# Two heads to a maximum, one bank to an exponential, and the causal mask in 64-row pieces

## The diff under test

The six banks of `PA` and `PB` become one tensor. The maxima now use two buffers of two banks: two heads of a unit lie side by side, and one `tensor_reduce` takes both maxima. The scores for the exponentials use two single banks, one head each, and ScalarE writes one head per instruction. VectorE no longer adds the mask: TensorE adds it into both kinds of scores, by matmuls of a constant operand of 64 rows, two pieces of 64 columns for each head, issued alternately for the two kinds. The constants come by one DMA into the end of `W2`, which the experts no longer need then; the tiles of the old mask go.

```diff
...
-        PA = [psum("PA0", [128, 512]), psum("PA1", [128, 512])]
-        PB = [psum("PB0", [128, 1024]), psum("PB1", [128, 1024])]
+        PS = psum("PS", [128, 6 * 512])
+
+        def banks(first, n):
+            return PS[:, first * 512:(first + n) * 512]
+        PA = [banks(0, 1), banks(1, 1)]
+        PB = [banks(2, 2), banks(4, 2)]
+        PAIR_A = [banks(0, 2), banks(2, 2)]
+        ONE_B = [banks(4, 1), banks(5, 1)]
         PV = psum("PV", [128, 512])
         PM = psum("PM", [128, 512])
...
+        CAUSAL_ROWS = W2[:, NE * HB * D - 3 * 128:]
+        CAUSAL = CAUSAL_ROWS.bitcast(BF16).rearrange("p (k c n) -> p k c n", k=3, c=2)
...
-            MASKED = W1[:, 0:2 * T].rearrange("p (c t) -> p c t", c=2)
-            mask_w = W1[:, 2 * T:3 * T]
...
-                    pe.wait_ge(S["p_ready"], (b * UNITS + u + 1) * 2)
+                    pe.wait_ge(S["p_ready"], (b * UNITS + u + 1) * HG)
...
                 def score_t(b, bi, u, half, j):
 
                     g, t = divmod(u, NT)
-                    n = b * UNITS * 2 + u * 2 + half
                     h = g * HG + half * 2 + j
                     if half == 0 and j == 1 and t == 0:
                         pe.wait_ge(m_loaded[g], (b + 1) * 16 * M_DMAS)
-                    if j == 1 and not (isinstance(b, int) and b == 0 and u == 0):
-                        pe.wait_ge(S["p_ready"], n - 1)
+                    if not (isinstance(b, int) and b == 0 and u == 0 and half == 0):
+                        pe.wait_ge(S["p_ready"], (b * UNITS + u) * HG + half * 2 - j)
                     r = rows_of(h % 2, 0, ROWS)
-                    m = pe.matmul(PB[half][:, j * 512 + q0(t):j * 512 + T],
-                                  KO[r, bi % 2, keys_at(h), t * 128:(t + 1) * 128], QO[r, bi % 2, h // 2, q0(t):T],
-                                  start=True, stop=not causal)
-                    if causal and j == 0:
-                        for k in range(2):
-                            at = k * 512 + q0(t)
-                            m = pe.matmul(PB[half][:, at:at + 128], mask_b[:, :], ident_b[:, :],
-                                          start=False, stop=True)
-                    if j == 0:
-                        m.then_inc(S["b_full"], 1)
+                    return pe.matmul(ONE_B[j][:, q0(t):T],
+                                     KO[r, bi % 2, keys_at(h), t * 128:(t + 1) * 128], QO[r, bi % 2, h // 2, q0(t):T],
+                                     start=True, stop=not causal)
+
+                def mask_t(u, half, j, piece):
+
+                    g, t = divmod(u, NT)
+                    r = rows_of(j, 0, TILE_ROWS)
+                    at = piece * TILE_ROWS
+                    first = q0(t) + at
+                    return pe.matmul(ONE_B[j][:, first:first + TILE_ROWS], CAUSAL[r, 1, piece, :],
+                                     CAUSAL[r, 0, piece, at:at + TILE_ROWS], start=False, stop=piece == 1)
 
                 def score(b, bi, u, j):
 
@@ -442,30 +447,49 @@
                     g, t = divmod(u, NT)
                     h, i = g * HG + j, NT - 1 - t
                     n = b * UNITS * NT + u * NT + j
-                    if isinstance(b, int) and b == 0 and u == 0 and j == 0:
+                    first = isinstance(b, int) and b == 0 and u == 0
+                    if first and j == 0:
                         pe.wait_ge(filled, fills)
+                        if causal:
+                            pe.wait_ge(masks, 16)
                     if j == 0 and t == 0:
                         pe.wait_ge(qk_loaded[g], (b + 1) * 16 * QK_DMAS)
-                    if not (isinstance(b, int) and b == 0 and u == 0 and j < 2):
-                        pe.wait_ge(S["a_free"], n - 1)
+                    if j % 2 == 0 and not first:
+                        pe.wait_ge(S["a_free"], n - 2)
                     r = rows_of(h % 2, 0, TERM_ROWS)
-                    m = pe.matmul(PA[j % 2][:, 0:keys(i)], QO[r, bi % 2, h // 2, i * 128:(i + 1) * 128],
-                                  KO[r, bi % 2, keys_at(h), 0:keys(i)], start=True, stop=True)
-                    m.then_inc(S["a_full"], 1)
+                    at = j % 2 * 512
+                    return pe.matmul(PAIR_A[j // 2][:, at:at + keys(i)], QO[r, bi % 2, h // 2, i * 128:(i + 1) * 128],
+                                     KO[r, bi % 2, keys_at(h), 0:keys(i)], start=True, stop=not causal)
+
+                def mask(u, j, piece):
+
+                    g, t = divmod(u, NT)
+                    i = NT - 1 - t
+                    r = rows_of(j % 2, 0, TILE_ROWS)
+                    at = piece * TILE_ROWS
+                    first = j % 2 * 512 + i * 128 + at
+                    return pe.matmul(PAIR_A[j // 2][:, first:first + TILE_ROWS], CAUSAL[r, 2, piece, :],
+                                     CAUSAL[r, 0, piece, at:at + TILE_ROWS], start=False, stop=piece == 1)
 
                 def unit(b, bi, u):
                     st = stages(bi)
                     ahead = score_unit(b, bi, u)
 
                     for half in range(2):
-                        if ahead:
-                            score(*ahead, 2 * half)
-                        if "attend" in st:
-                            score_t(b, bi, u, half, 1)
-                        if ahead:
-                            score(*ahead, 2 * half + 1)
-                        if "attend" in st:
-                            score_t(b, bi, u, half, 0)
+                        for j in range(2):
+                            if ahead:
+                                a = score(*ahead, 2 * half + j)
+                            if "attend" in st:
+                                t = score_t(b, bi, u, half, 1 - j)
+                            for piece in range(2 if causal else 0):
+                                if ahead:
+                                    a = mask(ahead[2], 2 * half + j, piece)
+                                if "attend" in st:
+                                    t = mask_t(u, half, 1 - j, piece)
+                            if ahead:
+                                a.then_inc(S["a_full"], 1)
+                            if "attend" in st:
+                                t.then_inc(S["b_full"], 1)
...
                     for half in (0, 1):
                         if "attend" in st:
-                            n = b * UNITS * 2 + u * 2 + half
-                            act.wait_ge(S["b_full"], n + 1)
                             if half == 0 and not (isinstance(b, int) and b == 0 and u < 4):
                                 act.wait_ge(S["pv_done"], b * UNITS + u - 3)
-                            nc.scalar.activation(
-                                P[:, u % 4, 2 * half:2 * half + 2, q0(t):T],
-                                PB[half][:, :].rearrange("p (j s) -> p j s", j=2)[:, :, q0(t):T],
-                                ACT.Exp).then_inc(S["p_ready"], 1)
+                            for j in (1, 0):
+                                act.wait_ge(S["b_full"], (b * UNITS + u) * HG + half * 2 + 2 - j)
+                                nc.scalar.activation(P[:, u % 4, 2 * half + j, q0(t):T], ONE_B[j][:, q0(t):T],
+                                                     ACT.Exp).then_inc(S["p_ready"], 1)
...
                 def maximum(b, bi, u, j):
                     g, t = divmod(u, NT)
                     i = NT - 1 - t
+                    if j % 2 == 0:
+                        return
                     v.wait_ge(S["a_full"], b * UNITS * NT + u * NT + j + 1)
-                    at = j % 2 * 2 + j // 2
-                    mx = MX[:, bi % 2, g, i, at:at + 1]
-                    if causal:
-                        nc.vector.memset(carry[:, j % 2:j % 2 + 1], 0.0)
-                        ins = nc.vector.tensor_tensor_reduce(
-                            out=MASKED[:, j % 2, 0:keys(i)], in0=PA[j % 2][:, 0:keys(i)],
-                            in1=mask_w[:, T - keys(i):T], scale=1.0, scalar=-3e38, op0=ALU.add, op1=ALU.max,
-                            accum_out=mx)
-                    else:
-                        ins = nc.vector.tensor_reduce(mx, PA[j % 2][:, 0:keys(i)], AX.X, ALU.max)
-                    ins.then_inc(S["a_free"], 1)
+                    nc.vector.tensor_reduce(
+                        MX[:, bi % 2, g, i, :].rearrange("p (r k) -> p r k", r=2)[:, :, j // 2],
+                        PAIR_A[j // 2].rearrange("p (r s) -> p r s", r=2)[:, :, 0:keys(i)], AX.X, ALU.max
+                    ).then_inc(S["a_free"], 2)
...
-                        sp.wait_ge(S["b_full"], (b * UNITS + (g + 1) * NT) * 2)
+                        sp.wait_ge(S["b_full"], (b * UNITS + (g + 1) * NT) * HG)
...
-                nc.vector.memset(W1[:, 2 * T:3 * T - 128], 0.0).then_inc(masks, 1)
-                nc.vector.tensor_copy(W1[:, 3 * T - 128:3 * T], w("mask")).then_inc(masks, 1)
                 clear_values(v, CLEARED)
-                v.wait_ge(masks, 2)
...
```

(21 more changed lines are left out.)

## The computation

```python
# first attention, per head; scale = 128 ** 0.25
q = (x @ Wq.T) / scale; k = (x @ Wk.T) / scale; v = x @ Wv.T
out = softmax(q @ k.T) @ v
# second attention, per head; q and k are rotated, 4 heads share one k and v
scores = q @ k.T / sqrt(8) + triu(ones((s, s)), 1) * -1e9
out = softmax(scores) @ v
x = x + layernorm(attention(layernorm(x)))
```

## The kernel as it stood

| | before |
|---|---|
| median of 3 runs | 1433.46 us (1430.16 to 1436.06) |
| the profiled execution's own time | 1425.3 us |
| its span in the profile | 1423.5 us |
| busy: TensorE, VectorE, ScalarE, GpSimd | 1189.8, 1138.8, 876.3, 649.1 us |
| mean granted TensorE clock | 0.926 of full speed |

### One profiled run, no edit

The page is one execution under the profiler, slowest core; times in us unless marked ns, Lnnn a source line. Parts: engine busy times, 40 slices in busy tenths (PEclk is TensorE's granted clock), DMA queues, the critical chain, the costliest instruction groups (busy, mean ns, idle before and its releaser), DMA issues. The chain is left out here.

```text
span 1423.5 us, 24447 instructions
## 1 busy us (share of the span) xinstructions
PE 1189.8 (84%) x7410; PEld 599.0 (42%) x7410; DVE 1138.8 (80%) x3621; ACT 876.3 (62%) x1244; POOL 649.1 (46%) x802
## 2 busy tenths in 40 slices
PE   2878898898887859899999998849888888889864
PEld 0112222222222347677787777512333333333343
DVE  4768888888888887899999998956776666767667
ACT  1157677777776766688888887504555455555642
POOL 2412433443422684455565557733445355342345
PEclk9989999999999769999999999956999999999977
DMA  4232112112110001111111111111111111110001
GB/s 136 75 135 64 38 36 63 41 33 69 44 26 2 2 2 52 34 51 44 44 48 48 44 44 38 44 49 35 46 30 25 48 33 31 37 38 14 3 8 52
DMA packets 59379, 60.67 MB, mean 43 GB/s; under 512 B 12280, under 2 KB 49784, under 8 KB 59000
## 3 DMA queue, kind: packets, MB, share of 16 engines
q1 hardware_dynamic: 59272, 59.37, 14.9%
HBM read 46.34 MB, written 12.45 MB: 41 GB/s over the span
## 5 line engine op out<-in xcount | busy, mean ns | idle before, releaser
L517 ACT ACTIVATE arena<-PB 128x1024 f32<-128x1024 f32 (+3 forms) x512 | 441.3, 864 | 316.2 <-PE PB L434 180.3
L452 PE MATMUL PA<-ops 48*128 48x512 bf16 (+3 forms) x1024 | 329.3, 371 | 78.3 <-DVE MX L617 41.1
L617 DVE TENSOR_REDUCE MX<-PA 128x1 f32<-128x512 f32 x512 | 329.4, 680 | 78.1 <-PE PA L452 76.2
L612 DVE CUSTOM_DVE_ANT_0 W<-PA,W 128x256 f32<-128x256 f32 (+3 forms) x512 | 235.9, 485 | 123.8 <-issue 122.6
L428 PE MATMUL PB<-ops 50*128 50x512 bf16 (+3 forms) x1024 | 304.5, 363 | 23.9 <-DMA ops<-MT 22.8
L452 PEld LDWEIGHTS PA<-ops 48*128 48x128 bf16 x1024 | 82.9, 94 | 400.2 <-DVE MX L617 207.5
L414 PE MATMUL PV<-arena,VO 128*32 128x512 f32 (+3 forms) x2048 | 246.6, 555 | 5.4 <-ACT arena L517 5.3
L1064 DVE TENSOR_TENSOR HL<-arena,HH 128x512 fp32r<-128x512 f32 x256 | 231.5, 937 | 1.3 <-ACT HH L1268 1.2
L1264 ACT ACTIVATE arena<-PB,W 128x512 f32<-128x512 f32 x256 | 177.1, 692 | 74.2 <-DVE HL L1064 44.4
L1268 ACT ACTIVATE HH<-PB,W 128x512 fp32r<-128x512 f32 x256 | 177.2, 692 | 0.0
L543 POOL TENSOR_TENSOR MS<-zero,MX 128x16 bf16<-128x16 f32 x64 | 13.7, 214 | 339.7 <-DVE MX L617 203.9
(11 more groups left out here) (163 smaller groups left out, 1810.5 us busy)
## 6 DMA issues: line engine op xcount, KB each, us to landing
G<-gates SPq DMA_DIRECT2D x64, 256.0 KB, 3.3
scratch_q<-SPL SPq DMA_DIRECT2D x48, 128.0 KB, 2.3
ops<-scratch_q SPq DMA_DIRECT2D x128, 48.0 KB
ops<-scratch_q SPq DMA_DIRECT2D x128, 32.0 KB
ops<-MT SPq DMA_DIRECT2D x256, 2.0 KB
W<-w_dram SPq DMA_DIRECT2D x2, 2048.0 KB, 10.5
scratch_k<-SPL SPq DMA_DIRECT2D x24, 128.0 KB, 2.3
ops<-scratch_k SPq DMA_DIRECT2D x64, 48.0 KB
```

The lines of the kernel that those rows point to most:

```text
L452: m = pe.matmul(PA[j % 2][:, 0:keys(i)], QO[r, bi % 2, h // 2, i * 128:(i + 1) * 128], KO[r, bi % 2, keys_at(h), 0:keys(i)], start=True, s ...
L517: nc.scalar.activation(P[:, u % 4, 2 * half:2 * half + 2, q0(t):T], PB[half][:, :].rearrange("p (j s) -> p j s", j=2)[:, :, q0(t):T], ACT. ...
L612: ins = nc.vector.tensor_tensor_reduce(out=MASKED[:, j % 2, 0:keys(i)], in0=PA[j % 2][:, 0:keys(i)], in1=mask_w[:, T - keys(i):T], scale=1 ...
L617: ins = nc.vector.tensor_reduce(mx, PA[j % 2][:, 0:keys(i)], AX.X, ALU.max)
```

## On the chip

Run time went down by 1.2%.

| | before | after |
|---|---|---|
| median | 1433.93 us (1430.16 to 1436.06, 4 runs) | 1417.39 us (1409.96 to 1420.18, 4 runs) |
| ratio, 95% interval | | 0.9883 [0.9845, 0.9921] |
| the profiled execution: span, mean granted clock | 1423.5 us, 0.926 | 1415.7 us, 0.910 |

A forecast was written before the change was run, and what follows sets the result against it. No engine was taken as full; VectorE's saving met ScalarE's addition in the first attention, a waited-for bank limited the causal one. 1433 - 12 - 32 = 1389 us; predicted 1390 us, between 1343 and 1440.

The forecast's parts named there:

- A pair of maxima takes 1.21 us, an exponential of one head 0.6 us: Both attentions: a maximum over 1024 columns takes about 1.21 us instead of 2 x 0.68; a 512-column exponential 597 ns.
- a third of VectorE's 38 us: First attention: paired maxima save VectorE 0.29 us per unit, 38 us; a third, 12 us, was taken as gain.
- ScalarE's shallower buffers: Exponentials: their scores may run only two heads ahead instead of four, set against VectorE's saving in the first attention.
- ScalarE's added 44 us per attention: Both attentions: splitting adds 0.17 us per exponential, 0.34 us per unit, 44 us per attention on ScalarE.
- the waited-for bank is the limit: Causal attention: TensorE waits 75 us for a maximum to free its bank, ScalarE is half idle; 32 us gained.
- The way to the other side: Added 44 us show fully in the first attention, mask pieces eat the second's gain: 1470 us; slower got 0.18.

## Looking back

### Why the prediction was wrong

The main cause of the measured outcome: the forecast took most of its gain, 32 us, from a wait in the causal attention that held the matmuls for only 16.1 us in six of its eight steps. The change removed that wait, but these six steps took 301.8 us, and 301.2 before: 6.3 us more were waited for at the ends of two chains of work in queue order, on GpSimd and in the queue of transfers, 2.7 at the exponentials' banks, and values and projections took 7.0 us more at a lower clock. So the causal attention stayed at 422.3 us beside 420.3, while the first attention became 10.6 us shorter (458.2 to 447.6 us). These are single profiled executions, which differ by 7.8 us where the medians differ by 16.5.

- *A pair of maxima takes 1.21 us, an exponential of one head 0.6 us.* Right: 1.215 and 0.599 us.
- *In the first attention a third of VectorE's 38 us comes through, 12 us.* Right in size, 10.6 us, though the third was not worked out from anything, so that the size is in part luck. The reason that it gave, ScalarE's shallower buffers, is seen. In six steps 24.8 us of waits for maxima vanished, of which 6.7 us came through. Part went to new waits for the exponentials' banks (5.5 us) and for GpSimd's split (9.9 to 12.1 us); more went into the scores, from 122.8 to 133.9 us counted from start to start, as the two scores of a pair, which went together on two halves of the rows (732 of 768 before), now often go one after the other (522 of 768 go together), the second waiting for its bank.
- *ScalarE's added 44 us per attention weigh against it.* As a price, right; as time on the path, not shown before the maxima were out of the way: with the exponentials' part alone on two banks the first attention took 463.9 us, and with four banks 458.6, beside 458.2.
- *In the causal attention the waited-for bank is the limit: TensorE waits 75 us for it, and 32 us come through.* This is the step that failed. The 75 us stood in a row of the weight loads, which run beside the matmuls; the matmuls' own row for the same wait in the same stretch was 13.0 us. In six of the eight steps it was 16.1 us, so the matmuls stood idle for it for some 16.1 x 8 / 6 = 21 us in all (an estimate), less than the 32 that were forecast. And the step was not set by that wait alone. TensorE stopped in every step before already, up to 3.0 us for the transposes of the maxima and up to 2.7 us for the loaded maxima, and those stops end where GpSimd's 15.9 us in a row and the transfers' 13.4 us (1148.4 to 1161.75) end. Part of the freed time moved to the first of them: 10.5 us became 19.2 in six steps, while the stops at the second fell from 16.1 to 13.7.
- *Nothing was said of the clock.* It took about as much of the freed time as the two chains. After a stop of 3.84 us in a causal step the granted clock was 1.2 GHz, and in six causal steps its mean fell from 0.93 to 0.89; values and projections rose from 123.9 to 130.9 us with the same work. In these six steps TensorE had 1.2 GHz for 64.9 us, and 41.0 before. The kernel after, TensorE's stop and what follows it (the last three columns are the granted clock, DMA share and GB/s):

```profile
...
1143.50:1147.20 3.70, 0.00 (x0) 0.00 (x0) 0.96 (x1) 0.65 (x2) 3.32 (x6) 1.00 0.28 76
1148.30:1151.70 3.40, 3.40 (x40) 1.74 (x33) 1.56 (x3) 1.18 (x5) 0.00 (x0) 0.51 0.10 27
...
```

No instruction of TensorE lies in the first line, and the second runs at half of the full clock. With the stops for the transposes taken away, as told next, 1.2 GHz lasted 44.4 us. How much of the lower clock the stops made is not shown: without the mask pieces and with the same stops the mean clock was lower still, 0.83.

- That the chains ate part of it was tried. With the keys' split (into bf16 terms) on GpSimd moved behind the split of the maxima, and one group of loads moved behind the third group's maxima, the old kernel took 1397.08 us and the new one 1369.06: the change was then worth 28 us, and in the causal attention 11.0 us instead of none, still a third of the 32. By the whole times alone 28 and 16 are not clear of each other; the stages of single profiled executions and the vanished waits carry the reading. What is still missing in the causal attention stands at the loaded maxima, 14.4 us in six steps.
- *The way to the other side: the mask pieces and one bank per exponential eat the gain, 1470 us.* Not so for the pieces. Without them the kernel took 0.9867 of the old one's time, with them 0.9883; and with the chains opened 1366.86 us without and 1369.06 with them. The exponentials' single banks did take back much of the first attention's gain, as told above, but not the 44 us that this way needs.

### What to carry to other kernels

A wait before a weight load is not an idle array: read the matmuls' own row before taking a wait for a gain, and size the gain by it first (13.0 us here, where the weight loads' row showed 75.4). When engines work in the order of their queues, look for the runs without a gap on the engine that seems half idle, GpSimd here at 46% of the span; if one ends just where the limiting engine starts again, a faster middle can move the wait there, and then the order in that queue is worth changing: here two changed orders alone were worth 29 us on the old kernel, more than the change itself.

### What the runs showed of the hardware

Sixteen mask matmuls of 64 rows and 64 columns per unit, in place of four of 128 rows and 128 columns, cost TensorE nothing more (scores and masks 133.4 us in six steps, 134.6 before, waits left out); in the lines shown they follow scores on the same halves of the rows and run two at a time, four of them in 0.06 us. Full-height masks set behind every pair of scores, in the kernel before with one head per exponential on two banks, made it 170 us, at a mean clock of 0.88 beside 0.89 with the pieces. The Trainium skill, "TensorEngine Tiling (Array Packing)", Key Properties, says that changing the tiling mode, not just the tile, drains the TensorE; the trace agrees, with 0.32 us from the start of a pair of 512 columns to the full-height mask behind it, where a score in the same mode followed in 0.23 us.

Where TensorE was given less work its clock was lower: without the mask pieces the mean granted clock of six causal steps was 0.83 instead of 0.89, and values and projections took 9.4 us more; with the chains opened it was 0.86 instead of 0.92.
